# One queue for loads and stores: SyncE issues all transfers of the main loop in turn

## The chip, the cores and the metric

The kernel runs on one core of one Trainium2 chip. The metric is the device time in microseconds (us), median of several executions. A core has a matrix engine (TensorE, PE), VectorE (DVE), ScalarE (ACT), GpSimd (POOL) and SyncE (SP), which only issues transfers and waits. 16 DMA engines move data between HBM and the on-chip SBUF; SP and ACT each have one queue to them (q1 and q10 in this profile).

## The reference

```python
def reference(x, cond, W0, b0, W1, b1, W2, b2, weight, bias_k):
    # x (128, 64, 1024) f32, cond (128, 128), weight (8, 64, 64, 1)
    h = gelu(cond @ W0 + b0)
    h = gelu(h @ W1 + b1)
    att = softmax(h @ W2 + b2)                       # (128, 8)
    agg_w = einsum('bk,koi->boi', att, weight[..., 0])
    agg_b = att @ bias_k
    return x + einsum('boi,bih->boh', agg_w, x) + agg_b[:, :, None]
```

Each of the 128 samples gets its own 64x64 matrix, mixed from 8 with weights that come from a small network, and this matrix is applied to its 64x1024 block of x. x and the output are 33.55 MB each.

## The kernel before

Two samples make a pair: their 2 x 64 channels fill the 128 partitions, and their two mixed matrices stand on the diagonal of one 128x128 block. Two pairs make a tile of 1 MB (`PPT` = 2, `TW` = 2048 columns of f32); there are `TILES` = 32 tiles. SBUF holds a ring of `SLOTS` = 20 tiles. Semaphores for tiles come in `SEMS` = 4: tile t uses `x_in[t % 4]` when it has been loaded and `stored[t % 4]` when it has been stored, and at most four loads and four stores are under way.

A setup stage (to about 26 us) computes the attention and mixes the matrices; ScalarE's queue brings the weights for it (L172 to L181), ScalarE and VectorE copy the mixed matrices (L197, L258).

Main loop, per pair: GpSimd writes the block (`blocks`, L154), TensorE multiplies it with the two halves of the pair (L330), VectorE adds product, bias and x in place in the ring (L267) and raises `finished` by one. When both pairs of a tile are finished, it is stored from its slot.

Loads are issued by SP in program order. The first four go at once; loads 4 to 19 each wait for the landing of the load four before (L133); loads 20 to 31 also wait until the tile that had their slot has been stored (`stored`, L139), which is the tile 20 before. The instruction itself is in the helper `load` (L125). Stores are issued by ScalarE in `store` (L201), each behind `finished` and behind the landing of the store four before (L207 to L210). Neither queue waits for the issue of the other, only for landings.

Of the kernel before, what the change touches and what calls it, by code (L numbers as in the profile page):

```python
# [5 lines left out]
def cond_resid_kernel(nc, x, cond, w0, b0, w1, b1, w2, b2, weight, bias_k, out):  # L6
# [19 lines left out]
    PPT = 2  # L26
    TW = PPT * H
    TILES = PAIRS // PPT
    SEMS = 4
    SLOTS = 20  # L30
    BODIES = TILES // SEMS
    RING_BODIES = SLOTS // SEMS
    PPB = SEMS * PPT
# [3 lines left out]
    GROUPS = TR * 2  # L37
    assert GROUPS == NB and TG * B == BANK and ACC * HB == NB and SLOTS % SEMS == 0 and TILES % SEMS == 0
    assert B == P == cond.shape[1] == w0.shape[1] == w1.shape[1]
# [3 lines left out]
    out_tiles = out.rearrange("(t c s) i h -> t (s i) c h", c=PPT, s=2)  # L43

    ctx = ExitStack()
    with ctx:
        def sb(name, shape):
            return ctx.enter_context(nc.sbuf_tensor(name, shape, fp32))

        def sem(name):  # L50
            return ctx.enter_context(nc.semaphore(name))

        ring = sb("ring", [P, SLOTS * TW])
        wsets = sb("wsets", [P, 2, P])
# [35 lines left out]
        x_in = [sem(f"x_in{k}") for k in range(SEMS)]  # L90
        stored = [sem(f"stored{k}") for k in range(SEMS)]
# [13 lines left out]
        finished = sem("finished")  # L105
# [3 lines left out]
        def slot_columns(slot):  # L109

            return bass.ds(slot * TW, TW)

        def mixed_quarters(t, u):

            for r in range(2):
                for s in range(2):
                    yield (mixed[s * C:(s + 1) * C, t * 2 * TG:(t + 1) * 2 * TG, r, :]
                           .rearrange("p (g u) n -> p u g n", u=2)[:, u, :, :],
                           bank(2 * t + u, BANK)[r * C:(r + 1) * C, :]
                           .rearrange("p (g s n) -> p s g n", s=2, n=PAIRS)[:, s, :, :])  # L120

        @block.sync
        def _(sp):
            def load(tile, slot, k):
                sp.dma_start(ring[:, slot_columns(slot)].rearrange("p (c h) -> p c h", c=PPT),  # L125
                             x_tiles[bass.ds(tile, 1)].rearrange("t p c h -> (t p) c h")).then_inc(x_in[k], 16)

            for k in range(SEMS):
                load(k, k, k)

            with sp.Fori(1, RING_BODIES) as j:
                for k in range(SEMS):
                    sp.wait_ge(x_in[k], 16 * j)  # L133
                    load(SEMS * j + k, SEMS * j + k, k)

            with sp.Fori(RING_BODIES, BODIES) as j:
                for k in range(SEMS):
                    sp.wait_ge(x_in[k], 16 * j)
                    sp.wait_ge(stored[k], 16 * (j - (RING_BODIES - 1)))  # L139
                    load(SEMS * j + k, SEMS * (j - RING_BODIES) + k, k)  # L140

        @block.gpsimd
        def _(pool):
# [25 lines left out]
        @block.scalar  # L169
        def _(act):  # L170

            act.dma_start(cond_sb[:], cond).then_inc(cond_in, 16)  # L172
            act.dma_start(w0_sb[:], w0).then_inc(w0_in, 16)  # L173
            act.dma_start(b0_sb[:], b0.rearrange("(a p) -> a p", a=1)).then_inc(w0_in, 16)  # L174
            act.dma_start(w1_sb[:], w1).then_inc(w1_in, 16)
            act.dma_start(b1_sb[:], b1.rearrange("(a p) -> a p", a=1)).then_inc(w1_in, 16)
            act.dma_start(w2_sb[:], w2).then_inc(w2_in, 16)
            act.dma_start(b2_sb[:], b2.rearrange("(a k) -> a k", a=1)).then_inc(w2_in, 16)
            act.dma_start(wsets[:].rearrange("p u m -> p (u m)"),
                          weight.rearrange("k (g o) i a -> g k (o i a)", g=TR * TG)).then_inc(wsets_in, 16)  # L180
            act.dma_start(bias_sets[:], bias_k).then_inc(bias_sets_in, 16)  # L181


            act.wait_ge(h1_summed, 1)
            nc.scalar.activation(h1_t[:], h1_ps, ACT.Gelu).then_inc(h1_ready, 1)  # L185
            act.wait_ge(h2_summed, 1)
            nc.scalar.activation(h2_t[:], h2_ps, ACT.Gelu).then_inc(h2_ready, 1)

            act.wait_ge(max_ready, 1)
            nc.scalar.activation(exps[:], logits_ps, ACT.Exp, bias=neg_max[:],  # L190
                                 accum_out=exp_sum[:]).then_inc(exps_ready, 1)

            for u in range(2):
                for t in range(TR // 2, TR):
                    act.wait_ge(bank_mixed, u * TR + t + 1)
                    for to, source in mixed_quarters(t, u):
                        last = nc.scalar.copy(to, source)  # L197
                    last.then_inc(copied_high, 1)

            def store(tile, slot, k):  # L200
                act.dma_start(out_tiles[bass.ds(tile, 1)].rearrange("t p c h -> (t p) c h"),  # L201
                              ring[:, slot_columns(slot)].rearrange("p (c h) -> p c h", c=PPT)
                              ).then_inc(stored[k], 16)

            def body(j, slot, first):
                for k in range(SEMS):
                    act.wait_ge(finished, PPB * j + (k + 1) * PPT)  # L207
                    if not first:
                        act.wait_ge(stored[k], 16 * j)
                    store(SEMS * j + k, slot + k, k)  # L210

            body(0, 0, True)
            with act.Fori(1, RING_BODIES) as j:
                body(j, SEMS * j, False)
            with act.Fori(RING_BODIES, BODIES) as j:
                body(j, SEMS * (j - RING_BODIES), False)
            for k in range(SEMS):
                act.wait_ge(stored[k], 16 * BODIES)

        @block.vector  # L220
        def _(dve):
# [40 lines left out]
            def body(j, first_column):  # L262
                for n in range(PPB):
                    dve.wait_ge(multiplied, PPB * j + n + 1)
                    columns = ring[:, bass.ds(first_column + n * H, H)]
                    a = n % ACC
                    nc.vector.scalar_tensor_tensor(  # L267
                        out=columns, in0=psum[:, a * H:(a + 1) * H], scalar=bias_mixed[:, bass.ds(PPB * j + n, 1)],
                        in1=columns, op0=ALU.add, op1=ALU.add).then_inc(finished, 1)

            dve.wait_ge(bias_ready, 1)
            with dve.Fori(0, RING_BODIES) as j:
                body(j, j * (PPB * H))
            with dve.Fori(RING_BODIES, BODIES) as j:
                body(j, (j - RING_BODIES) * (PPB * H))

        @block.tensor
        def _(pe):
# [41 lines left out]
            def body(j, first_column, first):  # L320
                for k in range(SEMS):
                    pe.wait_ge(x_in[k], 16 * j + 16)
                    for c in range(PPT):
                        n = k * PPT + c
                        a = n % ACC
                        pe.wait_ge(staged, PPB * j + n + 1)
                        if not (first and n < ACC):
                            pe.wait_ge(finished, PPB * j + n - ACC + 1)
                        for b in range(HB):
                            last = nc.tensor.matmul(psum[:, (a * HB + b) * BANK:(a * HB + b + 1) * BANK],  # L330
                                                    blocks[:, a, :],
                                                    ring[:, bass.ds(first_column + n * H + b * BANK, BANK)],
                                                    start=True, stop=True)
                        last.then_inc(multiplied, 1)

            body(0, 0, True)
            with pe.Fori(1, RING_BODIES) as j:
                body(j, j * (PPB * H), False)
            with pe.Fori(RING_BODIES, BODIES) as j:
                body(j, (j - RING_BODIES) * (PPB * H), False)  # L340
# [24 lines left out]
```

## Time and profile before

| what | us |
|---|---|
| median of 3 runs | 168.23 (168.09 to 168.39) |
| the profiled execution | 168.23 |
| its span, first to last instruction | 166.4 |
| TensorE busy | 122.0 (73%) |
| VectorE busy | 91.6 (55%) |
| GpSimd busy | 37.6 (23%) |
| ScalarE busy | 9.3 (6%) |

Times in the trace run from the start of the span. SPq and ACTq are the parts of SP and ACT that issue transfers; an issue takes the time shown, the transfer itself goes on after it. "To landing" is from the issue to the arrival of the last of its data. Two lines of the page cut the span into 40 equal slices: the digits of "DMA" are the mean busy share of the 16 DMA engines in tenths (9 is 90% or more), those of "GB/s" what they moved. A share slightly over 1 comes from packets that overlap on an engine.

### The profile page before, as it was taken

The numbers are of one execution on the slowest core, as the hardware profiler recorded it, in microseconds if no ns is written. First come the engines' busy times: TensorE is split into PE (matmuls) and PEld (weight loads), VectorE is DVE, ScalarE is ACT, GpSimd is POOL, SyncE is SP. The second block draws the span as 40 slices with busy tenths as digits, with TensorE's granted clock in tenths as the row PEclk, the third lists the DMA queues.
The fourth block names the chain that finished last, engine by engine and source line by source line (L and its number), as shares of the span: only waits on it lengthen the run. The fifth ranks groups of instructions, "written<-read, shape, count | busy, mean of one in ns | idle before, by whom it ended". The sixth has DMA issues, their size and how long they took to land.

```text
span 166.4 us, 1774 instructions
## 1 busy us (share of the span) xinstructions
PE 122.0 (73%) x288; PEld 54.1 (33%) x288; DVE 91.6 (55%) x91; ACT 9.3 (6%) x22; POOL 37.6 (23%) x135
## 2 busy tenths in 40 slices
PE   0184806999999999999999999999999992000000
PEld 0162102444444444444444444444444440000000
DVE  1003691567777676777767777776777865000000
ACT  0331770000000000000000000000000000000000
POOL 2000005224233332423333242332324200000000
PEclk9999999999999999999999999999999999655555
DMA  4999999999999999999999999999999999999995
GB/s 146 412 378 408 410 410 409 410 410 418 423 418 416 419 422 420 419 422 420 422 417 424 419 422 418 419 419 423 419 420 417 420 423 418 422 420 424 416 423 212
DMA packets 18153, 67.48 MB, mean 405 GB/s; under 512 B 1252, under 2 KB 1766, under 8 KB 18150
## 3 DMA queue, kind: packets, MB, share of 16 engines
q1 hardware_dynamic: 8704, 33.56, 50.1%
q10 hardware_dynamic: 9446, 33.89, 49.9%
q8 instruction: 1, 0.02, 0.0%
q14 instruction: 2, 0.02, 0.0%
HBM read 33.89 MB, written 33.55 MB: 405 GB/s over the span
## 4 chain that ended last, share of the span: by engine, by line
PE 70%; DVE 6%; DMA 5%; ACTq 2%; issue 1%; POOL 0%; ACT 0%; DVEq 0%; POOLq 0%
PE psum L330 67%; DMA b_sb<-in_L_cond_b_dram 5%; DVE mixed L258 4%; PE psum L304 1%; DVE ring L267 1%; DVE att_blocks L242 0%; PE psum L314 0%; PE psum L294 0%; ACTq L174 0%; POOL blocks L154 0%; PE psum L296 0%; ACTq L173 0%; PE psum L299 0%; ACTq L172 0%; DVE bias_mixed L251 0%
## 5 line engine op out<-in xcount | busy, mean ns | idle before, releaser
L330 PE MATMUL psum<-ring,blocks 128*128 (+1 forms) x256 | 112.1, 601 | 5.8 <-POOL blocks L154 5.8
L267 DVE SCALAR_TENSOR_TENSOR ring<-psum,bias_mixed,ring 128x1024 f32 x64 | 82.1, 1283 | 32.3 <-PE psum L330 32.3
L330 PEld LDWEIGHTS psum<-ring,blocks 128*128 128x128 f32 x256 | 49.4, 194 | 69.1 <-issue 69.1
L154 POOL COPY blocks<-mixed 64x64 f32 (+1 forms) x128 | 36.5, 285 | 94.1 <-PE psum L330 67.4
L258 DVE COPY mixed<-psum 64x256 f32<-64x256 f32 x16 | 6.7, 422 | 0.3
L197 ACT COPY mixed<-psum 64x256 f32<-64x256 f32 x16 | 5.9, 366 | 4.7 <-PE psum L304 4.5
L304 PE MATMUL psum<-att_blocks,wsets 32*128 32x512 f32 x16 | 4.2, 1134 | 1.6 <-DVE att_blocks L242 1.0
L282 PE MATMUL psum<-identity,cond_sb 128*128 128x128 f32 x1 | 0.5, 472 | 5.2 <-DMA cond_sb<-in_cond_dram 5.2
L231 DVE TENSOR_REDUCE neg_max<-psum 128x1 f32<-128x8 f32 x1 | 0.2, 165 | 6.8 <-PE psum L296 6.8
L286 PE MATMUL psum<-ones,b_sb 1*128 1x128 f32 x2 | 0.8, 498 | 2.3 <-DMA b_sb<-in_L_cond_b_dram 2.3
L228 DVE COPY cond_t<-psum 128x128 f32<-128x128 f32 x1 | 0.3, 291 | 3.9 <-PE psum L282 3.9
L251 DVE COPY bias_mixed<-psum 64x64 f32<-64x64 f32 x2 | 0.4, 216 | 2.7 <-PE psum L314 2.7
L282 PEld LDWEIGHTS psum<-identity,cond_sb 128*128 128x128 f32 x1 | 0.2, 178 | 5.2 <-DMA cond_sb<-in_cond_dram 5.2
L304 PEld LDWEIGHTS psum<-att_blocks,wsets 32*128 32x128 f32 x16 | 1.1, 306 | 2.2 <-issue 1.3
L185 ACT ACT_TABLE_LOAD x1 | 1.3, 1283 | 5.1 <-issue 5.1
L286 PEld LDWEIGHTS psum<-ones,b_sb 1*128 1x128 f32 x2 | 0.5, 308 | 2.6 <-DMA b_sb<-in_L_cond_b_dram 2.6
L299 PE MATMUL psum<-identity,att 128*128 128x128 f32 x1 | 0.5, 477 | 1.2 <-DVE att L236 1.2
L190 ACT ACT_TABLE_LOAD x1 | 1.3, 1283 | 0.0
L242 DVE TENSOR_TENSOR att_blocks<-psum,group_mask 128x256 f32<-128x256 f32 x2 | 0.8, 420 | 0.6 <-PE psum L299 0.6
L294 PE MATMUL psum<-b_sb,ones 1*128 1x8 f32 x2 | 0.6, 367 | 0.4 <-DMA b_sb<-in_L_cond_b_dram 0.4
L290 PE MATMUL psum<-ones,b_sb 1*128 1x128 f32 x2 | 0.8, 496 | 0.2 <-DMA b_sb<-in_L_cond_b_dram 0.2
L292 PE MATMUL psum<-h_t,w_sb 128*128 128x128 f32 x2 | 0.8, 502 | 0.0
(26 smaller groups left out, 8.6 us busy)
## 6 DMA issues: line engine op xcount, KB each, us to landing
ring<-in_x_dram SPq DMA_DIRECT2D x32, 1024.0 KB, 18.8
out_dram<-ring ACTq DMA_DIRECT2D x32, 1024.0 KB, 15.6
w_sb<-in_L_cond_W_dram ACTq DMA_DIRECT2D x2, 64.0 KB
wsets<-in_L_cond_weight_dram ACTq DMA_DIRECT2D x1, 128.0 KB, 9.4
cond_sb<-in_cond_dram ACTq DMA_DIRECT2D x1, 64.0 KB, 4.4
b_sb<-in_L_cond_b_dram ACTq DMA_DIRECT2D x2, 0.5 KB
w_sb<-in_L_cond_W_dram ACTq DMA_DIRECT2D x1, 4.0 KB
b_sb<-in_L_cond_b_dram ACTq DMA_DIRECT2D x1, 0.0 KB
```

The lines of the kernel that those rows point to most:

```text
L154: last = nc.gpsimd.tensor_copy(blocks[rows, a, s * C:(s + 1) * C], mixed[rows, :, :, bass.ds(pair, 1)].rearrange("p o r n -> p (o r n)"))
L185: nc.scalar.activation(h1_t[:], h1_ps, ACT.Gelu).then_inc(h1_ready, 1)
L190: nc.scalar.activation(exps[:], logits_ps, ACT.Exp, bias=neg_max[:], accum_out=exp_sum[:]).then_inc(exps_ready, 1)
L197: last = nc.scalar.copy(to, source)
L242: last = nc.vector.tensor_tensor(out=att_blocks[:, :, s, :], in0=att_ps.rearrange("p (n s) -> p s n", s=2)[:, s:s + 1, :].to_broadcast([P, ...
L258: last = nc.vector.tensor_copy(to, source)
L267: nc.vector.scalar_tensor_tensor(out=columns, in0=psum[:, a * H:(a + 1) * H], scalar=bias_mixed[:, bass.ds(PPB * j + n, 1)], in1=columns, ...
L286: nc.tensor.matmul(h1_ps, b0_sb[:], ones[:], start=True, stop=False)
L290: nc.tensor.matmul(h2_ps, b1_sb[:], ones[:], start=True, stop=False)
L292: nc.tensor.matmul(h2_ps, w1_sb[:], h1_t[:], start=False, stop=True).then_inc(h2_summed, 1)
L304: nc.tensor.matmul(bank(2 * t + u, BANK), wsets[rows, u, :], att_blocks[rows, :, :, :].rearrange("p g s n -> p (g s n)"), start=True, stop ...
L330: last = nc.tensor.matmul(psum[:, (a * HB + b) * BANK:(a * HB + b + 1) * BANK], blocks[:, a, :], ring[:, bass.ds(first_column + n * H + b ...
```

## The change

ScalarE's store loop is removed. SP's third loop (loads 20 to 31) is removed too, and in its place SP runs through all 32 tiles in unrolled code: it waits until the tile is finished and until the store four before has landed, issues the store, and then, for tiles 3 to 14, issues the load of the tile 17 further on (`tile - LAG + SLOTS`, `LAG` = 3), whose slot belongs to the tile stored three before; that load waits for the landing of that store. Loads 0 to 19 are issued as before, and all of them before the first store. ScalarE issues only the weights. What is moved and computed is the same.

```diff
+    LAG = 3
...
-            with sp.Fori(RING_BODIES, BODIES) as j:
-                for k in range(SEMS):
-                    sp.wait_ge(x_in[k], 16 * j)
-                    sp.wait_ge(stored[k], 16 * (j - (RING_BODIES - 1)))
-                    load(SEMS * j + k, SEMS * (j - RING_BODIES) + k, k)
+
+            def refill(tile):
+                k = tile % SEMS
+                sp.wait_ge(x_in[k], 16 * (tile // SEMS))
+                sp.wait_ge(stored[k], 16 * ((tile - SLOTS) // SEMS + 1))
+                load(tile, tile % SLOTS, k)
+
+            for tile in range(TILES):
+                k = tile % SEMS
+                sp.wait_ge(finished, PPT * (tile + 1))
+                if tile >= SEMS:
+                    sp.wait_ge(stored[k], 16 * (tile // SEMS))
+                sp.dma_start(out_tiles[tile], ring[:, slot_columns(tile % SLOTS)].rearrange("p (c h) -> p c h", c=PPT)
+                             ).then_inc(stored[k], 16)
+                if tile >= LAG and tile - LAG + SLOTS < TILES:
+                    refill(tile - LAG + SLOTS)
+            for k in range(SEMS):
+                sp.wait_ge(stored[k], 16 * BODIES)
...
-            def store(tile, slot, k):
-                act.dma_start(out_tiles[bass.ds(tile, 1)].rearrange("t p c h -> (t p) c h"),
-                              ring[:, slot_columns(slot)].rearrange("p (c h) -> p c h", c=PPT)
-                              ).then_inc(stored[k], 16)
-
-            def body(j, slot, first):
-                for k in range(SEMS):
-                    act.wait_ge(finished, PPB * j + (k + 1) * PPT)
-                    if not first:
-                        act.wait_ge(stored[k], 16 * j)
-                    store(SEMS * j + k, slot + k, k)
-
-            body(0, 0, True)
-            with act.Fori(1, RING_BODIES) as j:
-                body(j, SEMS * j, False)
-            with act.Fori(RING_BODIES, BODIES) as j:
-                body(j, SEMS * (j - RING_BODIES), False)
-            for k in range(SEMS):
-                act.wait_ge(stored[k], 16 * BODIES)
```

## Rows read from the trace of the kernel before

**Rows 1.** The page: busy times, and the DMA lines over the span.
```profile
PE 122.0 (73%) x288; PEld 54.1 (33%) x288; DVE 91.6 (55%) x91; ACT 9.3 (6%) x22; POOL 37.6 (23%) x135
...
DMA  4999999999999999999999999999999999999995
...
DMA packets 18153, 67.48 MB, mean 405 GB/s; under 512 B 1252, under 2 KB 1766, under 8 KB 18150
```

**Rows 2.** Table by stretch: stretch and length, engines' busy time, clock, DMA share, GB/s.
```profile
12.00:33.00 21.00, 12.51 (x33) 5.11 (x34) 10.73 (x26) 7.01 (x19) 3.40 (x12) 1.00 1.03 409
...
36.00:130.00 94.00, 94.00 (x220) 41.70 (x220) 70.30 (x55) 0.00 (x0) 31.06 (x110) 1.00 1.02 420
...
140.00:164.00 24.00, 0.00 (x0) 0.00 (x0) 0.01 (x1) 0.00 (x0) 0.00 (x0) 0.56 1.03 421
```

**Rows 3.** Chain that ended last, in order of time: start, us, what.
```profile
26.48 112.08 PE psum L330 x256
...
138.72 1.28 DVE ring L267
```

**Rows 4.** Timeline: issues of loads 8, 15, 20, 31 and of stores 0, 3, 25, 31.
```profile
17.68 0.38 SPq L125 DMA_DIRECT2D ring<-in_x_dram  x1
...
35.59 0.38 SPq L125 DMA_DIRECT2D ring<-in_x_dram  x1
...
59.03 0.38 SPq L125 DMA_DIRECT2D ring<-in_x_dram  x1
...
114.01 0.38 SPq L125 DMA_DIRECT2D ring<-in_x_dram  x1
...
33.60 0.42 ACTq L201 DMA_DIRECT2D out_dram<-ring  x1
...
43.90 0.39 ACTq L201 DMA_DIRECT2D out_dram<-ring  x1
...
141.50 0.39 ACTq L201 DMA_DIRECT2D out_dram<-ring  x1
...
156.41 0.39 ACTq L201 DMA_DIRECT2D out_dram<-ring  x1
```

**Rows 5.** Queues over the span (packets, MB, share), and from 12 to 33 us.
```profile
q1 hardware_dynamic: 8704, 33.56, 50.1%
q10 hardware_dynamic: 9446, 33.89, 49.9%
...
q1 hardware_dynamic: 2222, 8.58, 102.4%
q10 hardware_dynamic: 26, 0.01, 0.2%
```

**Rows 6.** The queue that is active from 140 to 160 us.
```profile
q10 hardware_dynamic: 2184, 8.42, 102.5%
```

**Rows 7.** Issues of 156 us to the end: KB, us to landing.
```profile
out_dram<-ring ACTq DMA_DIRECT2D x1, 1024.0 KB, 9.6
```

**Rows 8.** Duration of an issue, ns, least, median, most; loads, then stores.
```profile
L125 SPq DMA_DIRECT2D ring<-in_x_dram x32: 382/382/640, 0.7 to 114.0; - x32
L201 ACTq DMA_DIRECT2D out_dram<-ring x32: 380/385/475, 33.6 to 156.4; - x32
```

**Rows 9.** Issues from 36 to 110 us: count, KB, median us to landing.
```profile
out_dram<-ring ACTq DMA_DIRECT2D x17, 1024.0 KB, 19.7
ring<-in_x_dram SPq DMA_DIRECT2D x15, 1024.0 KB, 19.9
```

## The prediction

> **What bounds the kernel now.** I read the busy lines of the page first, and they mislead: TensorE is busy for 73% of the span and the chain of waits is put down to it, but its last group ends at 138.6 us and VectorE's last tile at 140.0 us, while the span is 166.4 us [rows 1, 3]. Nothing computes in the last 26 us. The line to look at is the one of the DMA: its 16 engines stand at 9 tenths from the second slice to the last, with 67.5 MB moved at a mean of 405 GB/s [rows 1]. The table by stretch confirms it: a share of 1.02 to 1.03 in each of three stretches, namely loads alone (12 to 33 us, 409 GB/s), loads and stores together (36 to 130 us, 420 GB/s) and stores alone (140 to 164 us, 421 GB/s) [rows 2]. So the kernel is bound by the DMA engines from about 3 us to the end, and a change of issue order can move the time only through (a) the price of a transferred tile, or (b) a hole in the queue.
>
> What a tile (1 MB, one transfer) costs I take from the cadence of issues, since an issue waits for the landing of the transfer four before it. Loads alone: tiles 8 and 15 are issued at 17.68 and 35.59 us, so 17.91/7 = 2.56 us each. Stores alone: tiles 25 and 31 are issued at 141.50 and 156.41 us, so 14.91/6 = 2.485 us each. Both together: loads 20 and 31 are issued at 59.03 and 114.01 us, so 54.98/11 = 5.00 us for one load and one store [rows 4]. Each of the two pure stretches has its bytes on one queue only (q1 loads, q10 stores), so one queue keeps all engines occupied in either direction [rows 5, 6].
>
> A check of these prices on the kernel before: load 15 is issued at 35.59 us, as load 11 lands. From there 20 loads and 32 stores are left: 20 x 2.56 + 32 x 2.485 = 51.2 + 79.5 = 130.7 us, hence an end at 166.3 us. The last store is issued at 156.41 us and takes 9.6 us to land, which is 166.0 us [rows 4, 7]. The sum by direction overshoots by 0.3 us. Running the two directions on two queues at once thus gains next to nothing over running them one after the other: 0.3 us over some 18 pairs.
>
> **The change part by part.**
>
> *ScalarE loses its 32 stores (L200 to L218).* It has nothing else to do after the copies of L197, so the 32 issues of 0.385 us free nothing. Its weights stay where they are. Cost and gain nil.
>
> *SP gets them, in program order with its loads.* 64 issues of 0.38 us are 24.6 us of a 166 us span [rows 8]; in a period of 5.0 us there are two issues, 0.77 us. The cover is the work already in the queue, counted below; without it an issue would be 0.38 us of idle engines. SP is unrolled for these 32 tiles; a register move of 29 ns before most issues goes away, under the same cover.
>
> *The first store comes later.* It is now issued at 33.60 us, when tile 0 is finished [rows 4]. After the change SP must first issue loads 4 to 19, each behind the landing of the load four before it. Load 15 still goes at 35.59 us; without stores in between load 19 goes 4 x 2.56 us later, at 45.8 us, and store 0 at about 46.2 us. Stores 0 to 3 follow at once: tiles are finished every 3.43 us from 33.6 us on (the 32nd at 140.0 us), so tile 3 is there at 43.9 us [rows 3, 4]. No byte is lost by this: the engines load in that time what they would have loaded later. It costs only if loads alone are dearer than loads mixed with stores, which is the 0.3 us above at most.
>
> *Each refill waits for a store three back, and all later stores queue behind that wait.* This is the wait that could open a hole. Loads 16 to 19 are in the queue until 45.8 + 10.2 = 56.1 us, store 0 lands at 58.5 us. SP stands at that wait and issues nothing. Behind store 0 lie stores 1, 2 and 3, which is 7.5 us of work; load 20 is issued at 58.6 us (59.03 now) and store 4 (finished at 33.6 + 4 x 3.43 = 47.3 us) right after. From then on a landing of one store releases one load and one store, with three loads and three stores already queued: 15 us of work. After store 14 no refill is left and each store waits for the one four before it, with three behind it, 7.5 us, just as now. So the thinnest cover is 7.5 us against issues of 0.4 us: no hole.
>
> *Do loads come late for TensorE?* Load 20 lands about 58.6 + 7.5 + 2.6 = 68.6 us (now 59.0 + 19.9 = 78.9 us). TensorE starts at 26.48 us and takes 3.50 us a tile, so it wants tile 20 at 96.5 us. Load 31 is issued when store 11 lands, 71.1 + 7 x 5.05 = 106.4 us (now 114.0 us), and lands at about 124 us; it is wanted at 26.5 + 31 x 3.5 = 135 us. The margin is 11 us [rows 3, 4, 9]. TensorE's end stays at 138.6 us, and store 31 is issued at about 156 us, 16 us after its tile is finished. What is late next is therefore again nothing but the queue.
>
> *The price of a pair in one queue* is what the trace of before doesn't show. The order in the queue is 20 loads, stores 0 to 3, then load and store in turn (load 20, store 4, ... load 31, store 15), then stores: 25 changes of direction. Nearest rows: pure runs on one queue, 2.56 + 2.485 = 5.045 us, which contain everything that the end of a transfer costs, but no change of direction. From below: the changes could let a load be as cheap as a store, 2 x 2.485 = 4.97 us. From above: a hole of one packet at each change. A transfer is 8704/32 = 272 packets, 17 on each of 16 engines [rows 5], so a packet lasts 2.56/17 = 0.15 us, and 25 of them 3.8 us. I take 5.045 us: the pure runs are measured on one queue, and packets of opposite direction one after the other on the same engine are just what the mixed stretch already has, at no loss.
>
> The Trainium skill (DMA: Bandwidth & Descriptors, "Two DMAs through the same engine are not ordered") says that descriptors of one queue start in order but are pipelined, with the read and the write side apart; by it a change of direction needs no pause. Its section "Queues, rings and completion order" says that an engine alternates between queues packet by packet; by that rule the one thing removed here is the fine alternation, whose whole worth the check above puts at 0.3 us. No row of before shows the pause itself.
>
> **Sum.** Against the profiled execution (166.4 us span, 168.23 us in all, so 1.8 us around it; 168.23 is also the median): load 15 at 35.59 us, plus the same 130.7 us, gives 166.3 us where now it is 166.0 us. A part of the gain of mixing (12 pairs instead of 18) may stay, so +0.1 us: span 166.5 us, time 168.3 us.
>
> **Rivals.**
> 1. *A pause at changes of direction.* It decides from 14 ns per change on (0.34 us / 25). One packet each would give 168.3 + 3.8 = 172.1 us, half of one 170.2 us. For it: a queue of alternating 1 MB transfers has never run here. Against: pure runs lose nothing at the end of a transfer (17 packets in 2.56 us), and the mixed stretch alternates far more often at 420 GB/s. Chance 0.32, mostly at its lower end, which includes the loss of all the gain of mixing (up to 18 x 0.045 us = 0.8 us by the cadence of 5.00 us against 5.045 us, 169.0 us).
> 2. *Coarse alternation is better than packets from two queues:* all pairs at 4.97 us, 12 x 0.075 = 0.9 us, giving 167.4 us. For it: loads alone are the dearest stretch, and that cost looks tied to many loads at a time. Against: the load-only stretch grows by 12 us. Chance 0.21.
> 3. *Order starves somebody:* SP stands at a refill while finished tiles wait. It would need the cover of 7.5 us or the margin of 11 us to vanish; a queue empty at the first refill alone would cost some 2 us (170.3 us). Chance 0.03.
> 4. *The change does nothing that can be seen,* the forecast: 168.3 us, own range 168.0 to 168.6 us, chance 0.44.
>
> **The numbers.** About 0.2% (0.34 us) is what a measurement can tell from no change: faster 0.21, same 0.44, slower 0.35. The range reaches from all of rival 2 to the half packet of rival 1: 167.3 to 170.2 us.
>
> **What would show it.** Right: DMA share 1.02 to 1.03 in every stretch; all large transfers on q1; first store at about 46 us; no gap in the stretch from 56 to 62 us; load 31 issued near 106 us; landings of loads after the first 20 near 17 us, of stores up to 20 us; TensorE still ending at 138.6 us. Wrong: a rate under 415 GB/s between 60 and 120 us (rival 1), above 422 GB/s there (rival 2), a share under 1 or TensorE waiting for a load (rival 3).

## The result and the profile after

| | median us | ratio to before (95% interval) |
|---|---|---|
| before | 168.26 (168.09 to 168.39) | |
| changed | 169.45 (169.11 to 169.55) | 1.007 (1.0058 to 1.0082) |

The change costs 1.2 us. The time lies outside the forecast's own 168.0 to 168.6 us and inside the whole range; "no difference that can be seen" was the likeliest case and did not come.

The profiled execution of the changed kernel has a span of 167.6 us (166.4 before) and a time of 169.39 us. Busy times, the DMA line and the queues on its page:

```profile
PE 122.6 (73%) x288; PEld 54.2 (32%) x288; DVE 91.7 (55%) x91; ACT 9.3 (6%) x22; POOL 37.6 (22%) x135
...
DMA  4999999999999999999999999999999999999993
...
q1 hardware_dynamic: 17408, 67.11, 98.9%
q10 hardware_dynamic: 742, 0.34, 0.7%
q8 instruction: 1, 0.02, 0.0%
q14 instruction: 2, 0.02, 0.0%
```

The engines' work is what it was [rows 1], all 64 large transfers are now on q1 [rows 5], and the DMA engines stay full to the last slice. No computing engine took over as the bound. TensorE's last group still ends long before the end:

```profile
26.66 112.68 PE psum L324 x256
...
139.50 1.28 DVE ring L261
```

That is 139.3 us for TensorE and 140.8 us for VectorE, 0.8 us later than before [rows 3] and 27 us ahead of the end. What SP issues, in order (timeline; start, duration of the group, line, count):

```profile
0.75 45.42 SPq L126 DMA_DIRECT2D ring<-in_x_dram  x20
46.39 3.65 SPq L149 DMA_DIRECT2D out_dram<-ring  x4
59.73 0.38 SPq L126 DMA_DIRECT2D ring<-in_x_dram  x1
60.20 0.44 SPq L149 DMA_DIRECT2D out_dram<-ring  x1
...
107.41 1.76 SPq L126 DMA_DIRECT2D ring<-in_x_dram  x1
109.30 48.36 SPq L149 DMA_DIRECT2D out_dram<-ring  x17
```

Store 0 goes at 46.39 us (forecast 46.2), load 20 at 59.73 us (58.6), load 31 at 107.41 us (106.4). The order plays out as it was worked out. So the lost time must be in how fast full queues are drained. Table by stretch, changed kernel (stretch, length, busy times of PE, PEld, DVE, ACT, POOL, clock, DMA share, GB/s):

```profile
12.00:33.00 21.00, 12.49 (x32) 5.05 (x33) 10.03 (x25) 7.17 (x19) 2.83 (x10) 1.00 1.03 409
33.00:46.00 13.00, 13.00 (x31) 5.70 (x30) 9.90 (x8) 0.00 (x0) 4.55 (x16) 1.00 1.03 411
46.00:60.00 14.00, 14.00 (x34) 6.27 (x33) 10.54 (x9) 0.00 (x0) 4.55 (x16) 1.00 1.02 411
60.00:120.00 60.00, 60.00 (x141) 26.55 (x140) 44.85 (x36) 0.00 (x0) 19.94 (x70) 1.00 1.03 420
140.00:164.00 24.00, 0.00 (x0) 0.00 (x0) 0.79 (x1) 0.00 (x0) 0.00 (x0) 0.59 1.02 421
164.00:165.00 1.00, 0.00 (x0) 0.00 (x0) 0.00 (x0) 0.00 (x0) 0.00 (x0) 0.50 0.73 299
165.00:166.00 1.00, 0.00 (x0) 0.00 (x0) 0.00 (x0) 0.00 (x0) 0.00 (x0) 0.50 0.16 66
166.00:167.00 1.00, 0.00 (x0) 0.00 (x0) 0.00 (x0) 0.00 (x0) 0.00 (x0) 0.50 0.09 37
```

The same view of the kernel before, in stretches that the rows ahead of the prediction don't have:

```profile
33.00:46.00 13.00, 13.00 (x31) 5.72 (x31) 9.55 (x8) 0.00 (x0) 3.98 (x14) 1.00 1.03 418
...
46.00:60.00 14.00, 14.00 (x34) 6.24 (x33) 10.51 (x9) 0.00 (x0) 4.80 (x17) 1.00 1.02 418
...
164.00:165.00 1.00, 0.00 (x0) 0.00 (x0) 0.00 (x0) 0.00 (x0) 0.00 (x0) 0.50 0.33 131
165.00:166.00 1.00, 0.00 (x0) 0.00 (x0) 0.00 (x0) 0.00 (x0) 0.00 (x0) 0.50 0.06 25
```

Two things differ. From 33 to 60 us the changed kernel moves 411 GB/s where before it was 418: 27 us x 7/418 = 0.45 us. And the end is longer drawn out: after 165 us only a few of the 16 engines still work (0.06 is one of 16), and the changed kernel has such a tail for 2 us where it was 1 us. From 60 to 120 us, where the one queue alternates, the rate is 420 GB/s as before [rows 2]: no sign of a price for turns.

The trace also records, for each transfer, when each of its 16 shares (one per DMA engine) has landed. From these I work out two numbers for each kernel: the time from the first share of load 3 to the first share of the last store (how long the unhindered engines need), and how long after that first share the last share of the last store lands (the lag of the slowest engine). The record does not name the engine of a share, so "the slowest engine" stands for the last share of the 16.

```
kernel                                first share, us   lag of the last, us
before (store 0 at 33.6 us)                149.97          1.57
changed                                    150.42          2.15
changed, a second profiled execution       150.38          2.18
```

The sum of both is 1.04 us more after than before, close to the 1.2 us of the spans: 0.46 us is in the first share and 0.58 us is the lag. At the end more than one engine is late. The last three shares of the last store come 1.06, 1.42 and 1.57 us after the first in the kernel before, and 1.01, 1.99 and 2.15 us after it in the changed one.

### The profile page after: what moved, and what is told of

It reads as the page before. It is cut to its first block, busy times and chain, and to the rows that moved or that the text cites. A ratio compares the mean times of both kernels' runs of the same rounds, so it can differ in the third digit from the quotient of the medians.

```text
span 167.6 us, 1614 instructions
## 1 busy us (share of the span) xinstructions
PE 122.6 (73%) x288; PEld 54.2 (32%) x288; DVE 91.7 (55%) x91; ACT 9.3 (6%) x22; POOL 37.6 (22%) x135
## 4 chain that ended last, share of the span: by engine, by line
PE 70%; DVE 6%; DMA 5%; ACTq 2%; issue 1%; POOL 0%; ACT 0%; DVEq 0%; POOLq 0%
PE psum L324 67%; DMA b_sb<-in_L_cond_b_dram 5%; DVE mixed L252 4%; PE psum L298 1%; DVE ring L261 1%; DVE att_blocks L236 0%; PE psum L308 0%; PE psum L288 0%; ACTq L188 0%; POOL blocks L168 0%; PE psum L290 0%; PE psum L293 0%; ACTq L187 0%; ACTq L186 0%; DVE bias_mixed L245 0%
## 5 line engine op out<-in xcount | busy, mean ns | idle before, releaser
L282 PE MATMUL psum<-cond_t,w_sb 128*128 128x128 f32 x2 | 0.8, 502 | 0.0
```

The source lines that it names most:

```text
L282: nc.tensor.matmul(h1_ps, w0_sb[:], cond_t[:], start=False, stop=True).then_inc(h1_summed, 1)
```

## The experiments

**The changed kernel again**, beside the next three.

> The changed kernel once more, on the same chip as the three others, for comparison: 169.45 us, ratio 1.007. Also whether the last 2 us of its span, in which a single DMA engine works alone (share 0.06), are there in each execution or came from one hiccup.

169.53 us, ratio 1.0074 (1.0061 to 1.0086). The tail is there again (share 0.65, 0.16 and 0.07 in the three last stretches), so it is no hiccup.

**One queue, early first store.**

```diff
-    LAG = 3
+    LAG = 5
...
-            with sp.Fori(1, RING_BODIES) as j:
-                for k in range(SEMS):
-                    sp.wait_ge(x_in[k], 16 * j)
-                    load(SEMS * j + k, SEMS * j + k, k)
+            for tile in range(SEMS, SLOTS - LAG):
+                sp.wait_ge(x_in[tile % SEMS], 16 * (tile // SEMS))
+                load(tile, tile, tile % SEMS)
...
-                sp.wait_ge(stored[k], 16 * ((tile - SLOTS) // SEMS + 1))
+                if tile >= SLOTS:
+                    sp.wait_ge(stored[k], 16 * ((tile - SLOTS) // SEMS + 1))
...
-                if tile >= LAG and tile - LAG + SLOTS < TILES:
+                if tile - LAG + SLOTS < TILES:
```

> Still one queue, but SP issues store 0 as soon as tile 0 is finished: loads 0 to 14 first, then store t and load t+15 in turn (LAG = 5). Theory (the loss comes from the longer stretch of loads alone, a load alone costs 2.56 us and a pair in mixed traffic some 0.07 us less than one load and one store run alone; about 5 pairs come back): 0.3 to 0.5 us of the 1.2 us lost return, time 168.9 to 169.1 us, and if the straggling engine of the end is part of the lateness too, down to 168.3 us. Rival (one queue costs a pause at each change of direction, 25 now and 34 here): no gain, 169.5 to 169.9 us.

168.96 us, ratio 1.0042 (1.0029 to 1.0055): 0.57 us of the loss are back, although there are more changes of direction. The rival expected 169.5 us or more and is out. But 0.7 us stay lost. First share 150.05 us, close to the kernel before; lag 2.37 us, no less than in the changed kernel. The first term is nearly gone, the second is whole.

**Two queues, late first store.**

```diff
+            act.wait_ge(x_in[3], 16 * 4)
             body(0, 0, True)
```

> The kernel before with its two queues, with one wait added on ScalarE: store 0 is held until load 15 has landed, which puts it near 46 us, as in the changed kernel. Theory (late first store): 168.7 us or more, up to the 169.45 us of the changed kernel. Rival (the single queue is the cost): 168.3 us, as before.

168.62 us, ratio 1.0022 (1.0013 to 1.0031). It costs 0.36 us, between the two expectations: the late store is a true cost, but only some 30% of the whole. First share 150.30 us, lag 1.57 us: here the first term is there and the second is not. With its neighbours it makes a square:

| | first store early | first store late |
|---|---|---|
| two queues | 168.26 | 168.62 |
| one queue | 168.96 | 169.53 |

Its columns differ by 0.36 and 0.57 us, its rows by 0.70 and 0.91 us. (By their intervals these differences carry an uncertainty of about 0.2 us, so whether a late store costs the same on one queue as on two is not settled.) The square has a flaw that no run removes: in both kernels with one queue the stores also moved from ScalarE's queue (q10) to SP's (q1), and two queues with their roles exchanged were not run.

**Coarser turns on one queue.**

```diff
-                if tile >= LAG and tile - LAG + SLOTS < TILES:
+                if tile % 2 == 1 and tile >= LAG and tile - LAG + SLOTS < TILES:
                     refill(tile - LAG + SLOTS)
+                    refill(tile - LAG + SLOTS + 1)
```

> The changed kernel with refills issued two at a time behind each second store, so the one queue has 13 changes of direction where it had 25; stretch of loads alone and bytes are the same. Late first store alone: 169.45 us, as the changed kernel. Pause at changes (1.2 us / 25 = 0.05 us each): 168.9 us. If on the contrary each change hides some latency of the loads (some 0.03 us each): 169.8 us.

170.03 us, ratio 1.0106 (1.0091 to 1.012): 0.5 us more with half as many changes of direction. Not a pause at changes, then; the opposite. The stretch with the turns is slower, and at the end more engines are late than in the changed kernel (0.73, 0.16 and 0.09 there). The profiled execution is the shortest of the four, 169.53 us, so these rows show the loss rather too small:

```profile
60.00:120.00 60.00, 60.00 (x142) 26.52 (x141) 44.86 (x36) 0.00 (x0) 19.92 (x70) 1.00 1.02 415
164.00:165.00 1.00, 0.00 (x0) 0.00 (x0) 0.00 (x0) 0.00 (x0) 0.00 (x0) 0.50 0.96 393
165.00:166.00 1.00, 0.00 (x0) 0.00 (x0) 0.00 (x0) 0.00 (x0) 0.00 (x0) 0.50 0.53 217
166.00:167.00 1.00, 0.00 (x0) 0.00 (x0) 0.00 (x0) 0.00 (x0) 0.00 (x0) 0.50 0.14 57
```

The loss falls in single moments: from 78 to 80 us this kernel moves 363 GB/s (share 0.99), where the changed one moves 422 (1.03). And of each two refills the second waits for a store only two back, so the length of the runs is not the only thing that differs.

**Finer turns, and their control.** Each transfer is cut into the two pairs of its tile (0.5 MB). In the alternating stretch the kernel waits for all that the store and the refill need, and then issues (only the issuing lines are shown, here and for the control):

```diff
...
+                for c in range(PPT):
+                    store(tile, c)
+                    if more:
+                        load(tile - LAG + SLOTS, c)
```

and the control the two halves of the store and then those of the load:

```diff
...
+                for c in range(PPT):
+                    store(tile, c)
+                for c in range(PPT):
+                    if more:
+                        load(tile - LAG + SLOTS, c)
```

> The changed kernel with each 1 MB transfer cut into two of 0.5 MB, and in the alternating stretch half a store, half a load, half a store, half a load: 49 changes of direction instead of 25. Theory (each change hides latency of loads, so finer turns are cheaper): 0.2 to 0.5 us less than its control with the halves of a tile together. Rival (a change costs a pause): more than the control. Against the changed kernel the halves themselves may cost something, which the control shows.

> Control for the kernel with halves in turn: the same 128 half transfers and the same waits, but both halves of a store and then both halves of a load, so 25 changes of direction as in the changed kernel. Against the changed kernel it shows the cost of a half transfer by itself: 64 more transfers, between nothing and 0.15 us each by one packet per engine, though most of that should be hidden; expected 169.5 to 170.5 us.

169.63 us (1.0088; 1.0074 to 1.0102) in turn, 169.71 us (1.0094; 1.008 to 1.0108) together. 24 more changes of direction make no difference that can be told (0.08 us), so neither a pause nor a gain per change. My idea that each change hides latency falls here, and what remains of it is only that the kernel with runs of 2 MB in one direction is worse than the one with runs of 1 MB. The control is 0.18 us above the changed kernel, no more than the uncertainty; it differs from it by 64 more transfers and by a store that waits for what its refill needs.

**What is the slow engine of the end waiting for?** In the profiles of all kernels that compute, one instruction fetch of 16 KB stands on queue q8 near 50 us. The queues from 49 to 52 us, kernel before:

```profile
q10 hardware_dynamic: 151, 0.62, 50.6%
q1 hardware_dynamic: 158, 0.62, 50.5%
q8 instruction: 1, 0.02, 2.1%
```

2.1% of 16 engines x 3 us is 1.0 us, on one engine. In the changed kernel this fetch starts at 50.20 us. Up to load 17 (first share 50.38 us) all shares of a load land within 0.34 us; of load 18 (52.93 us) 15 shares land within 0.33 us and one after 1.68 us, and so it stays at load 19 (0.32 and 1.63 us). Two kernels write out GpSimd's loop, to make more such fetches:

```diff
-            with pool.Fori(0, PAIRS // ACC - 1) as j:
+            for j in range(PAIRS // ACC - 1):
```

> The kernel before (two queues) with GpSimd's loop of 15 turns written out, so that GpSimd's code is much longer. In all traces so far a 16 KB instruction fetch (queue q8) occupies one DMA engine for about 1 us near 50 us, and at the end a single engine works alone for over a microsecond. Theory (that fetch is GpSimd's, and the engine that serves it is the straggler of the end): q8 shows more than one packet here, and if they fall on one engine the end is later by up to 1 us for each. Rival (the fetch is another engine's, or the straggler has another cause): one q8 packet and 168.3 us, as before.

> The same edit made to the changed kernel (one queue). If a fetch delays the same engine more when both directions share one queue (lag 1.3 us against 1.2 us so far), this kernel grows at least as much against 169.5 us as the two-queue one does against 168.3 us. If the straggler has nothing to do with fetches: 169.5 us.

Two queues: 168.21 us (1.0001; 0.9992 to 1.001). One queue: 169.75 us (1.0093; 1.0077 to 1.0109). The theory expected more 16 KB fetches. There is still one, so nothing ties it to the length of GpSimd's code; instead a third short one of 8 KB came up (q14):

```profile
q8 instruction: 1, 0.02, 0.0%
q14 instruction: 3, 0.02, 0.0%
```

With two queues this costs nothing (lag 1.44 us). With one queue the lag is 2.77 us in the profiled execution, and the median is 0.2 us above the changed kernel's, which is hardly more than its uncertainty. (The lags of 1.3 and 1.2 us that the expectation names are not those of the last store.)

The landings of this kernel say more than its time. Its 16 KB fetch comes 4 us later than in the changed kernel, at 54.22 us, and the late share comes later too: load 18 still lands within 0.36 us, and load 19 (first share 55.29 us) is the first with one share late, by 1.72 us. It is so in all eight profiled executions that compute with whole transfers: ahead of the 16 KB fetch no share is over 1.0 us late, and among the first transfers behind it one has its last share 1.5 to 1.9 us late. The third short fetch is at 59.27 us, and from store 2 to load 20 the lag goes from 1.89 to 2.78 us (2.00 to 2.14 us in the changed kernel).

**Transfers alone.** The next four leave out all computing: the weights are loaded, TensorE, VectorE and GpSimd do nothing, and each tile is stored as it was loaded. The helpers `load` and `store` wait as before for the landings of the load or store four before and of the store that frees a slot; a store waits for the landing of its tile in place of `finished`.

> Transfers alone: the weights are loaded, but TensorE, VectorE and GpSimd do nothing and x is stored as it was loaded. Two queues, loads on SP, stores on ScalarE, store 0 held until load 15 has landed, as in the late two-queue kernel (168.6 us). The code is short, so fetches of instructions during the transfers should be gone. If the straggling engine of the end comes from such fetches, it is gone too and the time is near 167.4 us; if it comes from the transfers themselves, 168.6 us.

> Transfers alone in the order of the changed kernel on one queue (20 loads, 4 stores, then load and store in turn). The direct comparison is with the two-queue one beside it, whose first store is as late. Theory A (one queue costs only through the engine that an instruction fetch delays): within 0.2 us of it. Theory B (one queue is itself dearer): 0.6 us or more above it, as 169.5 stands to 168.6 us.

These two have the first store behind load 15 (two queues) or after load 19 (one queue):

```diff
+            act.wait_ge(x_in[3], 16 * 4)
+            for tile in range(TILES):
+                store(act, tile)
```

```diff
+            for tile in range(TILES):
+                store(sp, tile)
+                if tile >= LAG and tile - LAG + SLOTS < TILES:
+                    load(sp, tile - LAG + SLOTS)
```

Two queues 167.78 us (0.9963; 0.995 to 0.9976), one queue 168.26 us (0.9989; 0.9979 to 1.0). The q8 fetch is gone from both, and with it most of the tail; one 8 KB fetch on q14 is left in each. With two queues the time lies between the two expectations, 167.4 and 168.6 us, nearer the one that put the late engine down to fetches. Two queues:

```profile
164.00:165.00 1.00, 0.00 (x0) 1.00 0.54 217
165.00:166.00 1.00, 0.00 (x0) 1.00 0.00 0
```

One queue:

```profile
164.00:165.00 1.00, 0.00 (x0) 1.00 0.72 295
165.00:166.00 1.00, 0.00 (x0) 1.00 0.03 12
```

The unhindered engines need within 0.1 us what they need with all the computing around them:

```
kernel                                first share, us   lag of the last, us
two queues, late store, computing          150.30          1.57
two queues, late store, transfers alone    150.36          0.63
one queue, late store, computing           150.42          2.15
one queue, late store, transfers alone     150.43          1.04
```

So the computing does not slow the transfers as such; what it adds is 0.9 us (two queues) and 1.1 us (one queue) of lag on the slowest engine. One queue is 0.48 us dearer even without it, and 0.91 us with it: theory A (at most 0.2 us) and theory B (0.6 us or more) both miss, the truth is between them. Taking away the computing takes away everything that comes with it, not the fetch alone.

The landings show what else does. In the changed kernel the second-latest share creeps from 0.28 us at store 3 to 0.95 us at store 11, with no fetch beside it. Behind an 8 KB fetch at 105.49 us a third share steps from 0.28 us (store 11) to 0.98 us (load 28). Behind the next one, at 121.26 us, one of these two steps from 1.1 us (load 30) to 1.85 us (load 31); they end at 1.01 and 1.99 us. So the 16 KB fetch is behind the last share, but without it the changed kernel would still end only 0.16 us sooner by these landings (an estimate, 2.15 less 1.99 us). With transfers alone on one queue the slowest share is 0.37 us late at store 14, 0.98 us at store 15 and 1.04 us at the end, with the 8 KB fetch of 124.42 us in between; on two queues it is 0.35 us at store 29 and 0.75 us at store 30, behind the fetch of 159.99 us. The lags at the end of these two, 1.04 and 0.63 us, are thus in good part one short fetch each.

**Transfers alone, each queue with both directions.**

```diff
+            for tile in range(0, SLOTS, 2):
+                load(sp, tile)
+            for tile in range(0, TILES, 2):
+                store(sp, tile)
+                if tile >= SEMS and tile - SEMS + SLOTS < TILES:
+                    load(sp, tile - SEMS + SLOTS)
```

ScalarE has the same lines for the odd tiles.

> Transfers alone, two queues, each with both directions: SP loads and stores the even tiles, ScalarE the odd ones; 20 loads first, then stores and refills in turn on each. It tells apart what makes a load cheap in mixed traffic. If two queues in work at once do it, loads alone run above 409 GB/s from 12 to 46 us and this kernel ends 0.8 us or more before the two-queue one with a late first store. If it is a load beside a store, loads alone stay at 409 GB/s and the time is that kernel's, within 0.3 us.

168.70 us (1.0017; 1.0003 to 1.0032). Loads alone, now on two queues, run no faster, so two queues by themselves do not make a load cheap. Loads alone (12 to 46 us), then the mixed stretch:

```profile
12.00:33.00 21.00, 0.00 (x0) 1.00 1.03 409
33.00:46.00 13.00, 0.00 (x0) 1.00 1.03 409
60.00:120.00 60.00, 0.00 (x0) 1.00 1.02 416
```

But the time is 0.9 us above the two-queue kernel with its late store, where 0.3 us were allowed. The mixed stretch runs at 416 GB/s, like that of the coarse turns (415). Why it does was not followed up; both queues may often have been at the same direction at once. No instruction fetch falls into its span, and yet the slowest share is up to 3.35 us late (store 27) and 1.77 us at the last store. Engines fall behind without any fetch, too, and on two queues as well.

**Transfers alone, first store at once.**

```diff
-            act.wait_ge(x_in[3], 16 * 4)
```

> Transfers alone, two queues, each store as soon as its tile has landed, so nearly all loads run beside stores (about 31 pairs instead of 12). Theory (a pair in mixed traffic costs 0.07 us less than apart): 19 x 0.07 = 1.3 us less than the two-queue one with a late first store. If the price of a load does not depend on what runs beside it: the same time.

167.13 us (0.9928; 0.9912 to 0.9944). 0.65 us less than with the late store, half of what was expected. A load beside a store is cheaper, and the early stretch shows it:

```profile
12.00:33.00 21.00, 0.00 (x0) 1.00 1.02 417
33.00:46.00 13.00, 0.00 (x0) 1.00 1.03 421
```

The worth of mixing is thus 0.65/19 = 0.03 us a pair here, and 0.36/6 = 0.06 us from the two real kernels with two queues, against the 0.07 us that I had assumed.

## Why the prediction was right or wrong

- *The bound, and where nothing changes:* right. The DMA engines were and are the only bound; ScalarE's freed time is worth nothing; TensorE and VectorE end 27 us early; no load comes late; the order came as forecast and the issue times within 1.3 us (the last store at 157.28 us, where about 156 us was forecast). Rival 3 (starving) did not occur: the share is 1.02 to 1.03 in all stretches to 164 us.
- *An issue costs 0.38 us:* wrong, and without effect that shows. Behind six or seven transfers in the one queue an issue takes up to 4.26 us (below); the DMA engines have work then (share 1.03 from 60 to 120 us).
- *"It costs only if loads alone are dearer than loads mixed with stores, which is the 0.3 us above at most":* this step named the cost rightly and sized it a little low. Isolated on two queues it is 0.36 us, on one queue 0.57 us. The forecast had a better figure at hand: 5.00 us for a load and a store together against 5.045 us apart is 0.27 us for the six pairs that are no longer mixed. It kept this cadence for Rival 1 (0.8 us over 18 pairs) and trusted the check (0.3 us over all).
- *The sum took the same 130.7 us, plus 0.1 us:* here the forecast failed. Its check of the kernel before compared a sum over pure prices with the landing of the last share of the last store, and took the agreement to 0.3 us for proof that mixing gains next to nothing. That end is set by the slowest of the 16 engines, whose lag grew from 0.49 us at load 11, where the check starts, to 1.57 us. Two terms of about 1 us cancelled. After load 3 there are 28 loads and 32 stores left, at the pure prices 28 x 2.56 + 32 x 2.485 = 151.2 us; the first share of the last store came after 149.97 us before and 150.42 us after, so mixing gains some 1.2 us and 0.8 us on the unhindered engines. The lag of the slowest one hid this gain in the check.
- *"I take 5.045 us", one queue alternating as dear as two pure runs:* the common rate came out better (420 GB/s from 60 to 120 us), but the term that the sum did not have is the lag, 2.15 instead of 1.57 us. One queue costs 0.70 us with an early first store, 0.91 us with a late one, 0.48 us with transfers alone. This is the larger part of the loss, and the forecast put it at nothing.
- *Rival 1, a pause at changes of direction:* its time at the lower end is near the one measured, its mechanism is refuted. With half the changes the kernel took 0.5 us more, with twice the changes no more than its control, and its own sign, under 415 GB/s between 60 and 120 us, is absent. The loss of mixing that it also lists is part of the cause, the lag is not in it. Above 169.0 us the range was built on the pause alone, so it is luck that 169.45 us lies in it.
- *The Trainium skill* (DMA: Bandwidth & Descriptors, "Two DMAs through the same engine are not ordered") says that descriptors of one queue are pipelined with read and write side apart; the 420 GB/s of the alternating stretch agree. The Trainium skill (the same page, "Rules for kernel authors") also says that spreading transfers over SP, ScalarE and GpSimd saves only issue time. Here two queues are 0.5 to 0.9 us (0.3 to 0.5%) faster while the DMA engines never lack work (share 1.02 to 1.03 to 164 us); the measurement decides, though the size is small.

Open: why engines fall further behind when both directions share one queue. Shown is that they do, in five profiled executions with computing on one queue and whole transfers (lag 2.15 to 2.77 us against 1.44 to 1.57 us in three with two queues). With transfers alone the times differ by 0.48 us, but the lags, 1.04 and 0.63 us, hold a short fetch each at different places. Fetches make steps in the lag; they do not explain the creep, nor why the lag of the changed kernel grows from 1.65 us at store 1 to 2.14 us at load 20, around the start of the turns. Whether one queue does it or the move of the stores to SP's queue was not separated.

## What to carry to other kernels

In a kernel bound by transfers, start the stores as early as the data allow, and try loads and stores on queues of their own: both orders here keep the DMA engines full and yet differ by 0.7%. Two queues are no gain by themselves; with both directions on each, transfers alone took 168.70 us, against 168.26 us on one queue and 167.78 us with a queue for each direction. When a sum over prices read off the issues is checked against the end of a kernel, check it against the shares of the transfers too: the end belongs to the slowest DMA engine, and a tail of low DMA share in the last microseconds is its signature. None of the versions tried that compute the full result is faster than the kernel before.

## What the hardware showed that I had not expected

- **Behind seven 1 MB transfers in one queue, an issue took 2 us and more.** Rows of the changed kernel for three issues: store 3 has seven transfers under way ahead of it (loads 16 to 19, stores 0 to 2), load 23 has six, store 8 seven.

```profile
47.85 2.19 SPq L149 DMA_DIRECT2D out_dram<-ring  x1
...
67.03 2.26 SPq L126 DMA_DIRECT2D ring<-in_x_dram  x1
...
73.02 4.26 SPq L149 DMA_DIRECT2D out_dram<-ring  x1
```

  In this trace all ten issues behind seven transfers took 2.07 us or more, those behind six between 0.38 and 2.26 us, and those behind four or five at most 0.47 us. Before, with four in flight on each queue, an issue never took over 0.64 us [rows 8]. Here it did no harm that shows, but whatever else the issuing engine had to do would have stood behind it.
- **An instruction fetch sets one DMA engine back.** The fetch of 16 KB takes 1.02 to 1.08 us, and behind it one share of 16 lands 1.68 us after the first in the changed kernel, where the other 15 land within 0.33 us. With the DMA engines always busy this share is still the late one, or one of them, 115 us later, at the end of the kernel. Fetches of 8 KB, of 0.31 us, are followed by steps of 0.2 to 0.9 us.
- **Loads alone run at 409 GB/s on one queue or two, stores alone at 421, both together at 420 to 421,** but at 415 with runs of 2 MB in one direction, and at 416 with both directions on each of two queues.
